# Tiles of 128 tokens in 16 slots, with Q and K per 512 tokens between them, x transposed by TensorE, dense scores, and one norm folded into the next

### What is the reference?

```python
# x: (8, 2048, 1024) float32, one batch per core; 8 heads of 128, blocks of 64 tokens
q, k, v = (x @ Wq + bq), (x @ Wk + bk), (x @ Wv + bv)     # (B, nb, 64, H, 128)
scores = einsum('bnqhd,bnkhd->bhnqk', q, k) * 128 ** -0.5   # inside a block only
probs = softmax(scores)
out = einsum('bhnqk,bnkhd->bnqhd', probs, v)
x = layernorm(x + out @ Wo + bo)                            # eps 1e-5
x = layernorm(x + x @ sign(weight).T)
```

### What does the change do?

The unit is now a tile of 128 tokens, and slots 0 to 15 each run V, attention, output product and, three tiles late, the FFN of one tile. Q and K are made for 512 tokens at a time in chunks of 128 features: those of the first 1024 tokens ahead of slot 0, the rest between the tiles of slots 4 to 6 and 8 to 10. Tiles 0 to 7 of x come as float32 into row buffers and are transposed by TensorE, with VectorE and ScalarE copying the results out; tiles 8 to 15 come once more as bfloat16 through three staging buffers, which they share with the FFN's weight, and are transposed by DMA. Wq comes in eight pieces, and the first Q runs over them with all eight banks open. Scores are 64 x 64 per block and head, without a mask, packed into one bank of 512 columns; VectorE subtracts the row maximum and writes the normalised probabilities of each block into the diagonal places of a buffer that was set to zero once. The first norm is not applied: the FFN takes the centred rows, and the second norm uses an epsilon that is worked out from the first variance. The sums of squares move from VectorE to ScalarE. The residual, both sums and the result stay in one row buffer per tile, nine in all.

```diff
+QK_IN_SLOT = {4: (24, 29), 5: (29, 34), 6: (34, 40), 8: (40, 45), 9: (45, 50), 10: (50, 56)}
...
+    u = [("T", i) for i in range(8)]
+    u += [("QK", n) for n in range(8)]
+    u += [("T", i) for i in range(8, 12)] + [("Q1", i) for i in range(4)]
+    u += [("T", i) for i in range(12, 16)] + [("Q1", i) for i in range(4, 8)]
+    u += [("QK", n) for n in range(8, 16)] + [("S", 0)] + [("QK", n) for n in range(16, 24)]
+    u += [("B", 0), ("B", 1)]
+    for t in range(NT):
+        first, rest = slot_chunks(t)
+        u += [("V", 2 * t), ("V", 2 * t + 1)]
+        if t + 1 < NT:
+            u += [("S", t + 1)]
+        u += [("QK", n) for n in first]
+        u += [("A", 2 * t), ("A", 2 * t + 1)]
+        if t >= FLAG:
+            u += [("F", 2 * (t - FLAG)), ("F", 2 * (t - FLAG) + 1)]
+        u += [("O", 2 * t), ("O", 2 * t + 1)]
+        u += [("QK", n) for n in rest]
+    for t in range(NT - FLAG, NT):
+        u += [("F", 2 * t), ("F", 2 * t + 1)]
...
+            def take(stage, i):
+                n = USE[stage, i]
+                if n >= 8:
+                    e.wait_ge(*evicted(*ORDER[n - 8]))
+                return pb[n % 8]
+            def transpose_x(t):
+                e.wait_ge(d_x[t], 16)
+                for hf in range(2):
+                    bank = take("T", 2 * t + hf)
+                    for c in range(4):
+                        k = hf * 4 + c
+                        mm = e.transpose(bank[:, c * 128:(c + 1) * 128],
+                                         row[t][:, k * 128:(k + 1) * 128], ident[:, :])
+                    mm.then_inc(pe_t, 1)
+            def q0():
+                banks = []
+                e.wait_ge(act_t, 4)
+                e.wait_ge(dve_t, 4)
+                for k in range(KC):
+                    e.wait_ge(d_wq[k], 16)
+                    for m in range(H):
+                        if k == 0:
+                            banks.append(take("QK", m))
+                        mm = e.matmul(banks[m][:, :], wq[:, k * D + m * 128: k * D + (m + 1) * 128],
+                                      xfm[0][:, k * 512:(k + 1) * 512],
+                                      start=(k == 0), stop=(k == KC - 1))
+                        if k == KC - 1:
+                            mm.then_inc(pe_qk, 1)
+            def q1_half(half):
+                e.wait_ge(act_t, 4 + 2 * (half + 1))
+                e.wait_ge(dve_t, 4 + 2 * (half + 1))
+                for u in range(4 * half, 4 * half + 4):
+                    bank = take("Q1", u)
                     for mi in range(2):
+                        m = 2 * (u % 4) + mi
+                        for k in range(KC):
+                            mm = e.matmul(bank[:, mi * 256:(mi + 1) * 256],
+                                          wq[:, k * D + m * 128: k * D + (m + 1) * 128],
+                                          xfm[1][:, k * 512 + half * 256: k * 512 + (half + 1) * 256],
+                                          start=(k == 0), stop=(k == KC - 1))
+                    mm.then_inc(pe_q1, 1)
+            def qk(n):
+                w, g, m = qk_chunk(n)
+                wt = (wq, wk)[w]
+                if n == 8:
+                    e.wait_ge(d_wk, 16)
+                if g >= 2 and w == 0 and m == 0:
+                    for j in range(GT):
+                        s = stage_no(g * GT + j)
+                        e.wait_ge(d_stT[s % NST], 16 * (s // NST + 1))
+                bank = take("QK", n)
+                for k in range(KC):
+                    mm = e.matmul(bank[:, :], wt[:, k * D + m * 128: k * D + (m + 1) * 128],
+                                  xfm[g % 2][:, k * 512:(k + 1) * 512],
+                                  start=(k == 0), stop=(k == KC - 1))
+                mm.then_inc(pe_qk, 1)
...
+            def scores(t):
+                g, j = divmod(t, GT)
+                if j == 0:
+                    if g == 1:
+                        e.wait_ge(act_q1, 4)
+                        e.wait_ge(dve_q1, 4)
+                    last_q, last_k = ((7, 15), (23, 23), (31, 39), (47, 55))[g]
+                    for n in (last_q - 1, last_q, last_k - 1, last_k):
+                        e.wait_ge(*qk_evicted(n))
+                bank = take("S", t)
+                for h in range(H):
+                    for b in range(2):
+                        c = h * 512 + j * 128 + b * BL
+                        mm = e.matmul(bank[b * BL:(b + 1) * BL, h * BL:(h + 1) * BL],
+                                      q_fm[g % 2][:, c:c + BL], k_fm[g % 2][:, c:c + BL],
+                                      start=True, stop=True)
+                mm.then_inc(pe_s, 1)
...
+            e.wait_ge(gp_id, 2)
+            for t in range(4):
+                transpose_x(t)
+            q0()
+            for half in range(2):
+                transpose_x(4 + 2 * half)
+                transpose_x(5 + 2 * half)
+                q1_half(half)
+            for n in range(8, 16):
+                qk(n)
+            scores(0)
+            for n in range(16, 24):
+                qk(n)
+            bo_effective()
+            for t in range(NT):
+                first, rest = slot_chunks(t)
+                v(t)
+                if t + 1 < NT:
+                    scores(t + 1)
+                for n in first:
+                    qk(n)
+                attn_out(t)
+                if t >= FLAG:
+                    ffn(t - FLAG)
+                out_proj(t)
+                for n in rest:
+                    qk(n)
+            for t in range(NT - FLAG, NT):
+                ffn(t)
...
+            def square(src, shift, out):
+                nonlocal n_sq
+                if n_sq:
+                    e.wait_ge(act_sq, n_sq)
+                e.activation(junk[:, :], src, AF.Square, bias=shift, scale=1.0,
+                             accum_out=out).then_inc(act_sq, 1)
+                n_sq += 1
+            def center(t):
+                e.wait_ge(dve_nm1, t + 1)
+                if t >= 2:
+                    e.wait_ge(d_cT[(t - 2) % NCT], 16 * ((t - 2) // NCT + 1))
+                e.activation(r1c[t % 2][:, :], row[t % NR][:, :], AF.Identity,
+                             bias=nm1[:, t:t + 1], scale=1.0).then_inc(act_cen, 1)
+                square(row[t % NR][:, :], nm1[:, t:t + 1], ssq1[:, t:t + 1])
+            def z_stats(t):
+                e.wait_ge(dve_nmz, t + 1)
+                square(row[t % NR][:, :], nmz[:, t:t + 1], ssqz[:, t:t + 1])
+                e.wait_ge(act_sq, n_sq)
+                e.wait_ge(dve_e2, t + 1)
+                e.activation(lnv[:, t:t + 1], ssqz[:, t:t + 1], AF.Ln,
+                             bias=eps2[:, t:t + 1], scale=1.0 / D).then_inc(act_ln, 1)
+                e.wait_ge(act_ln, t + 1)
+                e.activation(rstd[:, t:t + 1], lnv[:, t:t + 1], AF.Exp, scale=-0.5).then_inc(act_rstd, 1)
...
             def sign(lo, hi):
+                for i in range(lo, hi):
+                    s = i % NST
+                    e.wait_ge(d_stg[s], 16 * (i // NST + 1))
+                    e.activation(stg[s][:, :], stg[s][:, :], AF.Sign).then_inc(act_sign, 1)
...
+            for t in range(NT):
+                first, rest = slot_chunks(t)
+                v_evict(t)
+                if t + 1 < NT:
+                    exp(t + 1)
+                for n in first:
+                    qk_evict(n)
+                ao_evict(t)
+                if t >= FLAG:
+                    z_stats(t - FLAG)
+                center(t)
+                if t < FLAG:
+                    sign(3 * t, min(3 * t + 3, 8))
+                for n in rest:
+                    qk_evict(n)
+            for t in range(NT - FLAG, NT):
+                z_stats(t)
...
+            def softmax_in(t):
+                bank = bank_of("S", t)
+                e.wait_ge(pe_s, t + 1)
+                if t >= 2:
+                    e.wait_ge(dve_sub, t - 1)
+                e.tensor_reduce(smax[:, (t % 2) * H:(t % 2 + 1) * H],
+                                bank[:, :].rearrange("p (h k) -> p h k", h=H),
+                                axis=AX.X, op=ALU.max).then_inc(dve_max, 1)
+                e.wait_ge(dve_max, t + 1)
+                if t > 0:
+                    e.wait_ge(act_exp, t)
+                e.tensor_tensor(sc[:, :].rearrange("p (h k) -> p h k", h=H),
+                                bank[:, :].rearrange("p (h k) -> p h k", h=H),
+                                bass.AP(smax, (t % 2) * H, [[2 * H, 128], [1, H], [0, BL]]),
+                                ALU.subtract).then_inc(dve_sub, 1)
...
+                for b in range(2):
+                    ps_ = slice(b * BL, (b + 1) * BL)
+                    op = e.tensor_tensor(
+                        pn[t % 2][ps_, :].rearrange("p (h k) -> p h k", h=H)[:, :, b * BL:(b + 1) * BL],
+                        pe_[ps_, :].rearrange("p (h k) -> p h k", h=H),
+                        bass.AP(rden, b * BL * 2 * H + (t % 2) * H, [[2 * H, BL], [1, H], [0, BL]]),
```

(262 more changed lines are left out.)

678 lines of the change are left out of this document (167 added, 511 removed).

### What did one profiled run look like?

The page is one execution under the profiler, slowest core; times in us unless marked ns, Lnnn a source line. Parts: engine busy times, 40 slices in busy tenths (PEclk is TensorE's granted clock), DMA queues, the critical chain, the costliest instruction groups (busy, mean ns, idle before and its releaser), DMA issues.

```text
span 446.2 us, 6148 instructions; the slowest of 8 cores (443.2 to 446.2 us)
## 1 busy us (share of the span) xinstructions
PE 342.3 (77%) x2128; PEld 198.7 (45%) x2128; DVE 166.1 (37%) x399; ACT 137.6 (31%) x269; POOL 27.4 (6%) x44
## 2 busy tenths in 40 slices
PE   0000958699429999999999999999999999996340
PEld 0000843248304467448544844674486448442110
DVE  4000004113105642744275246427542743464332
ACT  0000432154601425334441624262335317241100
POOL 5410000000000010010001000100100000000000
PEclk9999985979859999999999999999999999999875
DMA  6999999932571393267246504831572431123002
GB/s 83 168 166 180 213 168 167 210 62 95 97 138 23 73 213 71 27 152 155 49 85 136 149 18 89 197 87 24 137 171 48 75 115 28 23 46 119 15 9 95
DMA packets 71169, 46.57 MB, mean 104 GB/s; under 512 B 59847, under 2 KB 59873, under 8 KB 71138
## 3 DMA queue, kind: packets, MB, share of 16 engines
q0 software_dynamic: 11952, 31.47, 33.3%
q1 hardware_dynamic: 59186, 14.70, 18.7%
HBM read 37.77 MB, written 8.39 MB: 103 GB/s over the span
## 4 chain that ended last, share of the span: by engine, by line
PE 66%; DMA 19%; DVE 4%; ACT 3%; issue 3%; SPq 3%; POOL 0%; DVEq 0%; ACTq 0%; POOLq 0%
PE pb L194 21%; PE pb L287 14%; PE pb L267 13%; PE pb L209 11%; DMA maskv<-mask_scratch 11%; DMA probsT<-probsn 4%; PE psc L242 2%; PE pb L275 2%; SPq L631 2%; PE psc L237 2%; PE pb L255 1%; DMA ln1fm<-ln1bf 1%; DMA mask_scratch<-ln1bf 1%; DVE sqs L495 1%; ACT v_tm L342 1%
## 5 line engine op out<-in xcount | busy, mean ns | idle before, releaser
L194 PE MATMUL pb<-x_fm,wq_sb 128*128 128x256 bf16 x512 | 59.9, 280 | 44.7 <-DMA x_fm<-x_bf 44.7
L287 PE MATMUL pb<-swt_sb,ln1fm 128*128 128x512 bf16 x256 | 63.4, 405 | 23.6 <-DMA ln1fm<-ln1bf 12.7
L194 PEld LDWEIGHTS pb<-x_fm,wq_sb 128*128 128x128 bf16 x512 | 50.8, 100 | 53.1 <-issue 46.2
L267 PE MATMUL pb<-wo_sb,ao_sb 128*128 128x512 bf16 x256 | 62.1, 386 | 1.5 <-ACT ao_sb L359 1.4
L194 PE MATMUL pb<-x_fm,wk_sb 128*128 128x256 bf16 x512 | 58.6, 275 | 3.7 <-ACT k_fm L329 3.7
L209 PE MATMUL pb<-wv_sb,x_fm 128*128 128x512 bf16 x256 | 59.2, 391 | 0.0
L194 PEld LDWEIGHTS pb<-x_fm,wk_sb 128*128 128x128 bf16 x512 | 50.0, 99 | 10.8 <-issue 3.9
L329 ACT ACTIVATE q_fm<-pb,bcol 128x256 bf16<-128x256 f32 x64 | 26.9, 470 | 85.3 <-PE pb L194 85.3
L287 PEld LDWEIGHTS pb<-swt_sb,ln1fm 128*128 128x128 bf16 x256 | 25.5, 103 | 57.2 <-issue 33.6
L538 DVE SCALAR_TENSOR_TENSOR r<-pb,ln 128x512 f32<-128x512 f32 x32 | 21.5, 688 | 76.3 <-PE pb L287 76.3
L459 DVE TENSOR_REDUCE ssum<-probsn 128x8 f32<-128x1024 bf16 x16 | 19.5, 1220 | 76.3 <-ACT probsn L349 76.3
(11 more groups left out here) (53 smaller groups left out, 189.5 us busy)
## 6 DMA issues: line engine op xcount, KB each, us to landing
x_tm<-x POOLq DMA_DIRECT2D x8, 1024.0 KB, 7.5
y<-outb POOLq DMA_DIRECT2D x7, 1024.0 KB, 6.0
x_bf<-x POOLq DMA_DIRECT2D x8, 512.0 KB, 9.5
wq_sb<-wq POOLq DMA_DIRECT2D x1, 2048.0 KB, 20.3
wk_sb<-wk POOLq DMA_DIRECT2D x1, 2048.0 KB, 33.2
wv_sb<-wv POOLq DMA_DIRECT2D x1, 2048.0 KB, 45.0
wo_sb<-wo POOLq DMA_DIRECT2D x1, 2048.0 KB, 59.3
sws_sb<-wf POOLq DMA_DIRECT2D x8, 256.0 KB, 53.7
```

The lines of the kernel that those rows point to most:

```text
L194: mm = e.matmul(bank[:, mi * GTOK:(mi + 1) * GTOK], wt[:, kk * D + m * 128: kk * D + (m + 1) * 128], x_fm[:, slot * 2048 + kk * GTOK: slot ...
L267: e.matmul(bank[:, 0:512], ao[:, s * 1024 + kk * 128: s * 1024 + (kk + 1) * 128], wo[:, kk * D + hf * 512: kk * D + (hf + 1) * 512], start ...
L287: mm = e.matmul(bank[:, 0:512], ln1fm[:, kk * GTOK + s * 128: kk * GTOK + (s + 1) * 128], swt[:, kk * D + hf * 512: kk * D + (hf + 1) * 51 ...
```

### How long did it take before?

| | before |
|---|---|
| median of 3 runs | 447.42 us (447.04 to 448.86) |
| profiled execution, its own time | 447.78 us |
| its span | 446.2 us |
| TensorE busy, matmuls | 342.3 us, 77% of the span, 2128 instructions |
| VectorE busy | 166.1 us, 37%, 399 instructions |
| ScalarE busy | 137.6 us, 31%, 269 instructions |
| chain that ended last | PE 66%, DMA 19%, DVE 4%, ACT 3% |
| mean granted TensorE clock | 0.935 |
| moved by the queue of GpSimd / by the transposes' queue | 31.47 MB / 14.70 MB |

### What was expected?

The TensorE matmul stream was taken to set the steady pace, with the gain at the start. Start 90 plus 200 + 56 gave 346 us dense; stalls of 15, 26 and 8 and a tail of 15 made 410, range 390 to 432.

### Faster or slower?

Change in run time: -5.3%.

The change takes 423.84 us (median of 4 runs, 423.62 to 424.65) against 447.82 us for the kernel before on the same chip; the ratio is 0.9466, 95% interval 0.9442 to 0.9491. It is faster by 5.3%. The time lies inside the range of the prediction and 13.8 us above its point.

The account below looks back on a forecast made before the run.

Parts of the forecast that it names:

- the time is gained at the start: Before slot 0: the old chain's 49.03 us on a small DMA behind weight loads and 16.60 us on a DMA transpose move.
- the dropped mask products and shorter scores: In each tile's TensorE work: mask products go and scores shorten, leaving about 1.5 us a tile for scores and attention.
- start, up to the bias product that ends ahead of slot 0: Ahead of slot 0: TensorE transposes x, Q of 1024 tokens runs by 56 us, K by 86, bias product ends near 90.
- dense rest: 16 tiles, late Q and K: After the start: 12.5 us a tile, 200 us for 16 tiles, plus 56 us for the remaining Q and K.
- slots 0 to 2 above dense: First three slots: no FFN covers evictions, and Sign, transposes and reloads share three buffers; 15 us added.
- two reloads of x: At tokens 1024 and 1536: the fourth x tile waits for a buffer behind the centering; about 13 us each, 26 in all.
- small bubbles and lowered clock: Added stalls from small bubbles and a lowered TensorE clock: 8 us.
- tail after the last matmul: End of the kernel, with three FFN tiles lagging: 15 us.
- The rival on the slower side: Staging buffers serialize behind ScalarE's queue; early slots and x reloads wait 20 us and more, clock halved: about 455 us; slower overall 0.05.
- The first four x tiles: At the start: loads move 181 GB/s, a 2.1 MB piece every 11.6 us, so x lands at about 18 us.

### Why was the prediction right, and 14 us short?

The forecast was 410 us, 390 to 432, with a chance of 0.93 for faster by over 0.5%. The kernel took 423.84 us, faster by 5.3%.

**Main cause: TensorE starts earlier.** The forecast was that the time is gained at the start, since TensorE sets the pace later and its columns hardly change. The traces show it: up to its first stream of matmuls TensorE was idle 44.7 us before and 9.1 us after, while busy time fell by only 5.2 us and all other idle time grew by 17.7. Those three add up to the 23.1 us between the spans. Putting the transposes of x back on the DMA, with the rest of TensorE's order as it was, began the first slot 60.5 us later and cost 59 us. Making the first Q wait for the whole of Wq cost 12 us. So the early start needs both, and nothing behind it gives it back: from slot 0 to the end the run with DMA transposes took 339.8 us, the change 338.4.

**Why the DMA transposes were late.** In that run six of eight transposes took 12.0 to 15.2 us each to issue while the weights moved, against 1.2 us in a quiet stretch; in the kernel before, the second of the two ahead of its first Q took 14.2 us. The Trainium skill, "DMA: Bandwidth & Descriptors", section "Issuing engines are not separate DMA queues", says that DMAs of SyncE and GpSimd run on the same 16 engines and interleave; the trace agrees with that: in the first 60 us of that run the packets of GpSimd's queue took 89.7% and those of SyncE's 13.3% of the time of the same 16 engines, and until the second half of Q began at 95.41 us their busy share was 1.06. On TensorE a float32 transpose of 128 x 128 has a median of 292 ns here, and all 64 were busy for 11.2 us. The Trainium skill, "TensorE: Matmul & The Clock Gate", section "Part 4: PE-mode transpose", gives about 275 ns for one in bfloat16 in a kernel; the order of size agrees.

**The dense scores count for less than their busy time.** I put the dropped mask products and shorter scores into the sum as less work for TensorE. Scores and mask took 26.5 us before and scores take 7.1 now, while the transposes of x added 11.2. Issuing the scores four times added 12.1 us of busy time and 5.2 us of time. So by this run somewhat under half of such work lies on the path; the rest falls into waits that the slots have anyway. At that rate the 19.4 us are worth some 8 us, an estimate.

**The terms of the sum, as forecast and as measured.**

| term | forecast | measured |
|---|---|---|
| start, up to the bias product that ends ahead of slot 0 | 90 us | 84.7 us |
| dense rest: 16 tiles, late Q and K | 256 us | 250 us (16 times 12.17 and 32 chunks of 1.72, from two slots without a gap) |
| slots 0 to 2 above dense | 15 us | 20 us (46.1 less three times 8.7, a tile without its FFN) |
| two reloads of x | 26 us | 30.4 us |
| small bubbles and lowered clock | 8 us | about 22 us, what is left of the span |
| tail after the last matmul | 15 us | 16.3 us (406.84 to 423.1) |

**The step that was mis-sized is the small bubbles and the clock.** Of the 22 us, 12.7 are idle time: 10.7 in which attention waits for ScalarE's copies of V from slot 3 on, and 2.0 for the FFN's weight. All such waits for V are 18.9 us in ten, against 4.3 in seven before, but 8.1 of them lie in slots 0 to 2, which have a term of their own. From 330.50 to 399.94 us, where no Q or K chunk stands between the tiles, 7.2 of 69.4 us were idle, while in 66.45 us with such chunks there was no gap at all. The other 9 us are slower matmuls. From 84.73 to 406.84 us TensorE was busy for 266.1 us, 16 more than the dense 250, and 7 of these lie in slots 0 to 2. The 9 that remain are four groups of 16 matmuls that took 6.40, 6.32, 5.59 and 5.14 us in place of 3.45 to 3.56, each close behind a wait of 2.0 to 17.4 us; not every wait did it, since after one of 2.10 us at 345.81 us the 16 took 3.45. TensorE runs at one of two levels, 2.4 or 1.2 GHz. The mean granted clock was 0.76 to 0.83 in the stretches with long waits in them, 84.73 to 167.75 and 234.20 to 264.80 us, 1.00 in the two slots without a gap, and 0.50 at the end of a long wait (238 to 242 us in the run with a fourth buffer), so a mean between is time at the lower level.

**Part of the fit is luck.** The start and the dense rest were put 11 us too high together, which hides part of the 24 us by which the other terms were too low; with these two right the sum would have been 399 us.

**The reloads were seen, and their reason only by half.** I said that the fourth tile of x waits for a staging buffer, behind the centering, 13 us in each of two places. TensorE waited 30.4 us there. Issuing the transposes of x ahead of that of the centred rows brought the wait to 13.2 us and the time down by 18.5 us, to 405.58 us. A fourth buffer on top, taken from those of the transposed centred rows, brought them to 9.6 us and 400.88 us. So the place in SyncE's queue was the larger part and the buffer the smaller. The 9.6 us that stay are in slot 8: three of the four transposes landed 3.2 to 3.3 us after their issue, the fourth 11.2 us after it, beside a store and a load of 512 KB each that GpSimd issued at the same moment. That this traffic is the reason is read from the timing; no run moved it.

**The rival on the slower side did not come.** It was that the staging buffers serialize Sign, loads and transposes so that the early slots and both reloads wait over 20 us each: about 455 us. The early slots were about 15 us long each and the reloads' longest wait 17.4 us. Leaving Sign out, so that the FFN takes the weight without its sign, saved 3.7 us only, since the waits for V fell by 8.4 us and others, for the FFN's weight and the probabilities' transpose, rose by 7.1.

**Open.** What holding the norm back and moving the squares to ScalarE are worth by themselves was not tried, nor what it is worth that Q and K of 1024 tokens stand ahead of slot 0, as work for TensorE while Wv and Wo land. The run with DMA transposes also moves 2.1 MB more in loads and as much in transposes than the change, and loads in another order, so its 59 us are not the price of the DMA transposes alone.

### What carries over to other kernels?

When the weights fill the DMA engines for the first tens of microseconds, what the first matmul needs should not stand behind them: here x came ahead of the weights, TensorE transposed it in 11.2 us, the first weight came in pieces, and TensorE idled 35.6 us less at the start. A queue that works in order must be read as a chain: 18.5 us hung on issuing four transposes behind one that waits for the latest result. Matmuls count for what the waits around them leave of them: here added scores cost 0.43 of their busy time.

### What did the hardware show that was not expected?

- Beside the weight loads a DMA transpose of one 128 x 1024 tile held SyncE for 12.0 to 15.2 us in six of eight cases; in quiet stretches it took 1.2 us.
- A DMA transpose of such a tile landed about 3.2 us after its issue, also when three were issued 1.4 us apart; one that was issued together with a store and a load of 512 KB took 11.2 us.
- The first four x tiles, first in GpSimd's queue, had landed by 12.8 us and were transposed by 16.5 us; I had put them at 18 us from the mean pace of the loads.
